# Dividing the attention sums amid the degree counts, and one projection with the root in it

## The diff under test

Seven things, nothing else:

1. VectorE's list in `middle` is written in another order. The three page operations stand ahead of the wait for the turned end sums; `types` stands behind `first_sums`; the ten line number operations stand ahead of the wait for the counts; the divisions of parts 0 and 1 stand behind the scan of the carries, those of parts 2 to 4 behind the run sums; the node's normalisation stands ahead of the last step of the counts; `m.norm` stands last, behind `split_pages`.
2. A part's division gets a fourth operation, which adds the upper half of the 256 channels to the lower, and TensorE sums a part with 8 matmuls in place of 16. These stand ahead of the counts' last transposes on TensorE.
3. ScalarE makes logarithm and exponential part by part.
4. The projection's batches are of 3 columns (9 batches, not 7), in both places that use it.
5. One matmul of 144 columns makes relation and root products; ScalarE copies the 48 root columns of a batch to `m.rooted` in a second copy, and VectorE's copy `rooted` with its wait is gone.
6. The transposes of the counts on TensorE and their copies on ScalarE stand amid the projection, behind batch 4 (`between`).
7. SP stores `inverse_table` amid the table's stores, behind the second of three pieces.

```diff
-    BATCHES = [range(b, min(b + 4, NB)) for b in range(0, NB, 4)]
+    BATCHES = [range(b, min(b + 3, NB)) for b in range(0, NB, 3)]
...
-        for j in (2, 4, len(self.BATCHES)):
+        for j in (3, 6, len(self.BATCHES)):
             sp.wait_ge(self.taken, j)
...
+            if j == 6:
+                between()
...
-                last = t.matmul(self.made_ps[j % 3][:, i * split:(i + 1) * split], x_t[:, b, :], weights[:, 0:split], start=True, stop=True)
+                last = t.matmul(self.made_ps[j % 3][:, i * outs:(i + 1) * outs], x_t[:, b, :], weights[:, :], start=True, stop=True)
             last.then_inc(self.products, 1)
-            for b in batch:
-                last = t.matmul(self.root_ps[:, b * FEATS:(b + 1) * FEATS], x_t[:, b, :], weights[:, split:], start=True, stop=True)
-        last.then_inc(self.rooted, 1)
+            if j == 4:
+                between()
...
+            a.activation(self.made[:, at, :], made[:, :, 0:split], ACT.Copy)
+            a.activation(m.rooted[:, at, :], made[:, :, split:], ACT.Copy).then_inc(self.taken, 1)
+            if j == 4:
+                between()
...
-        dve.wait_ge(self.rooted, 1)
-        v.tensor_copy(m.rooted[:, :, :].rearrange("p b f -> p (b f)"), self.root_ps)
...
+                for c in range(PARTS):
+                    pe.wait_ge(divided, c + 1)
+                    for i in range(FEATS // 2):
+                        last = t.matmul(node_sum_ps[:, part(c), :], m.ident[0:NP, 0:NP], rows[:, part(c), 1, i * FEATS:(i + 1) * FEATS], start=(i == 0), stop=(i == FEATS // 2 - 1))
+                last.then_inc(node_summed, 1)
...
+                for c in range(PARTS):
+                    act.wait_ge(rows_in[c], 16 * GROUP)
+                    a.activation(inverse[:, part(c), :], rows[:, part(c), 0, :], ACT.Ln).then_inc(logs, 1)
+                    act.wait_ge(logs, c + 1)
+                    a.activation(inverse[:, part(c), :], inverse[:, part(c), :], ACT.Exp, scale=-1.0).then_inc(inverted, 1)
...
+                def divide(parts):
+                    for c in parts:
+                        s_r, q = rows[:, part(c), 0, :], rows[:, part(c), 1, :]
+                        dve.wait_ge(inverted, c + 1)
+                        chain(v.tensor_tensor(s_r, s_r, inverse[:, part(c), :], ALU.mult))
+                        chain(v.tensor_tensor(q, q, inverse[:, part(c), :], ALU.mult))
+                        chain(v.scalar_tensor_tensor(q, s_r, -2.0, q, ALU.add, ALU.mult))
+                        v.tensor_tensor(q[:, :, 0:HALF_ROW], q[:, :, 0:HALF_ROW], q[:, :, HALF_ROW:], ALU.add).then_inc(divided, 1)
...
+                divide(range(0, 2))
                 dve.wait_ge(carry_turned, 1)
...
+                divide(range(2, PARTS))
```

More of the change, by code:

```diff
@@ L1070, in __init__ @@
         self.x_turned, self.x_ready, self.products = sem(f"x_turned{k}"), sem(f"x_ready{k}"), sem(f"products{k}")
[L1071 to L1072 removed]
+        self.taken, self.table_out = sem(f"taken{k}"), sem(f"table_out{k}")
+        self.turned_ps = [m.psum[i][0:FEATS, 0:3 * NP] for i in range(2)]
         self.made_ps = [m.psum[i][0:NP, :] for i in (2, 3, 6)]
[L1074 removed]
     def clear(self, pool):
@@ L1306, in _, with turn_whole @@
                 pe.wait_ge(next_ready, 1)
[L1307 to L1317, removed]
+                t.transpose(next_ps, next_t[:, 1:BLOCKS + 1], m.ident[0:RELATIONS, 0:RELATIONS]).then_inc(next_turned, 1)
+                def turn_whole():
+                    pe.wait_ge(whole_ready, 1)
+                    for r in range(RELATIONS):
+                        last = t.transpose(whole_ps[r], after[:, r, :], m.ident[0:BLOCKS, 0:BLOCKS])
+                    last.then_inc(whole_turned, 1)
+                project.products_of(pe, turn_whole)
             @block.scalar
@@ L1326, in _, with copy_counts @@
                                      facts_ps[i][h].rearrange("p (s r) -> p r s", r=128), ACT.Copy).then_inc(facts_back, 1)
[L1327 to L1336, removed]
+                for c in range(PARTS):
[3 more added lines that the diff above has]
+                    a.activation(inverse[:, part(c), :], inverse[:, part(c), :], ACT.Exp, scale=-1.0).then_inc(inverted, 1)
                 act.wait_ge(spread_ready, 1)
                 a.activation(t.root[:, :], t.mean[:, :], ACT.Sqrt).then_inc(root_ready, 1)
-                project.copies(act)
+                def copy_counts():
+                    act.wait_ge(whole_turned, 1)
+                    for h in range(2):
+                        a.activation(counts[:, 4 * h:4 * h + 4, :].rearrange("p r b -> p (r b)"), m.psum[4 + h][:, 0:4 * BLOCKS], ACT.Copy).then_inc(counts_ready, 1)
+                project.copies(act, copy_counts)
             @block.sync
@@ L1389, in _ @@
[L1389 to L1407, removed]
@@ L1408, in _ @@
-                chain(v.tensor_scalar(after[:, :, :], after[:, :, :], 1.0, None, ALU.max))
-                v.reciprocal(after[:, :, :], after[:, :, :]).then_inc(whole_ready, 1)
-                for c in range(PARTS):
-                    s_r, q = rows[:, part(c), 0, :], rows[:, part(c), 1, :]
-                    dve.wait_ge(inverted, c + 1)
-                    chain(v.tensor_tensor(s_r, s_r, inverse[:, part(c), :], ALU.mult))
-                    chain(v.tensor_tensor(q, q, inverse[:, part(c), :], ALU.mult))
-                    v.scalar_tensor_tensor(q, s_r, -2.0, q, ALU.add, ALU.mult).then_inc(divided, 1)
@@ L1418, in _ @@
-                dve.wait_ge(node_summed, 1)
-                chain(v.tensor_tensor(node_sum[:, :, :], node_sum_ps, m.node_has[:, :].unsqueeze(2).broadcast_to([NP, NB, FEATS]), ALU.mult))
-                chain(v.tensor_tensor(m.node_x[:, :, :], m.node_x[:, :, :], node_sum[:, :, :], ALU.subtract))
-                norm_vector(v, dve, chain, t, spread_ready, root_ready).then_inc(x_final, 1)
-                dve.wait_ge(counts_ready, 2)
[L1424 to L1428, removed]
@@ L1439, in _ @@
                 chain(v.tensor_scalar(m.spread[:, :], column_i[:, :, :].rearrange("p r f -> p (r f)"), feat_no[:, :], None, ALU.is_equal))
-                project.split_pages(dve, v)
+                dve.wait_ge(counted, 1)
+                for r in range(RELATIONS):
+                    chain(v.tensor_tensor_scan(run[:, :, r], keep, counts_ps[r], 0.0, ALU.mult, ALU.add))
+                v.tensor_copy(both[:, 0, :], run[:, 127, :]).then_inc(ends_ready, 1)
+                dve.wait_ge(ends_turned, 1)
@@ new lines, in _ @@
+                for i in range(2):
+                    chain(v.tensor_copy(last_t[:, i, :], ends_ps[i]))
+                chain(v.memset(carry_t[:, 0:1], 0.0))
+                v.tensor_tensor_scan(carry_t[:, 1:BLOCKS + 1], last_t[:, 1, :], last_t[:, 0, :], 0.0, ALU.mult, ALU.add).then_inc(carry_ready, 1)
+                divide(range(0, 2))
+                dve.wait_ge(carry_turned, 1)
+                chain(v.tensor_copy(carry[:, :], carry_ps))
+                for r in range(RELATIONS):
+                    chain(v.scalar_tensor_tensor(run[:, :, r], through[:, :], carry[:, r:r + 1], run[:, :, r], ALU.mult, ALU.add))
@@ new lines, in _ @@
+                divide(range(2, PARTS))
+                keep_next = m.keep[:, 1:129][:, ::-1]
+                for r in range(RELATIONS):
+                    chain(v.tensor_tensor_scan(after[:, r, ::-1], keep_next, run[:, ::-1, r], 0.0, ALU.mult, ALU.max))
+                chain(v.tensor_tensor_scan(back[:, ::-1], keep_next, keep_next, 1.0, ALU.mult, ALU.min))
+                v.tensor_scalar(heads[:, :], after[:, :, 0], m.keep[:, 0:1], None, ALU.mult).then_inc(heads_ready, 1)
+                dve.wait_ge(node_summed, 1)
@@ new lines, in _ @@
+                norm_vector(v, dve, chain, t, spread_ready, root_ready).then_inc(x_final, 1)
+                dve.wait_ge(next_turned, 1)
+                chain(v.tensor_copy(carry[:, :], next_ps))
+                for r in range(RELATIONS):
+                    chain(v.scalar_tensor_tensor(after[:, r, :], back[:, :], carry[:, r:r + 1], after[:, r, :], ALU.mult, ALU.max))
+                chain(v.tensor_scalar(after[:, :, :], after[:, :, :], 1.0, None, ALU.max))
+                v.reciprocal(after[:, :, :], after[:, :, :]).then_inc(whole_ready, 1)
@@ new lines, in _ @@
+                project.split_pages(dve, v)
+                dve.wait_ge(counts_ready, 2)
+                for r in range(RELATIONS):
+                    into = m.norm[:, :, :] if r == 0 else weighed[:, :, :]
+                    chain(v.scalar_tensor_tensor(into, types[:, 0:TABLE, :], float(r), counts[:, r, 0:TABLE].unsqueeze(2).broadcast_to(tabled), ALU.is_equal, ALU.mult))
+                    if r > 0:
+                        chain(v.tensor_tensor(m.norm[:, :, :], m.norm[:, :, :], weighed[:, :, :], ALU.add))
```

46 lines of the change are left out of this document (23 added, 23 removed).

## The computation

```python
def attention(feat, efeat, W_msg, b_msg, W_attn, b_attn, src, dst):
    e1 = (efeat @ W_msg + b_msg).reshape(E, 16, 16) * feat[src][:, :, None]
    e2 = (efeat @ W_attn + b_attn).reshape(E, 16, 16) * feat[src][:, :, None]
    attn = softmax of e2 over the edges of one dst
    return segment_sum(e1 * attn, dst).sum(axis=1)

def rgcn_conv(x, src, dst, edge_type, W, root, bias):
    msg = x[src] @ W[edge_type]
    cnt = zeros(nodes, 8).at[dst, edge_type].add(1.0)
    norm = 1.0 / maximum(cnt[dst, edge_type], 1.0)
    return segment_sum(msg * norm[:, None], dst) + x @ root + bias

x = layernorm(x + attention(...))
h = rgcn_conv(relu(rgcn_conv(x, ...W1, root1, b1)), ...W2, root2, b2)
out = layernorm(x + log_softmax(h))
```

## Baseline

| | |
|---|---|
| median of 3 runs | 2981.78 us (2974.8 to 2983.91) |
| profiled execution | 2982.52 us, of which the span from first to last instruction is 2980.7 us |
| granted clock of TensorE, mean | 0.929 |
| busy: TensorE, VectorE, ScalarE, POOL | 2419.6, 2482.3, 2035.5, 1879.7 us |
| last instruction of attention's block to the first of the next gather's | about 1720 to 1852.81 us of the span |

### Its profile

One profiled execution on the slowest core, in us unless ns is written; L12 is line 12 of the kernel. 1 busy time (PEld: TensorE's weight loads), 2 busy tenths in 40 slices (PEclk: granted clock), 3 DMA queues, 4 the chain that ended last, 5 costly groups with the idle time before them and its releaser, 6 DMA issues. The chain is left out here.

```text
span 2980.7 us, 39530 instructions
## 1 busy us (share of the span) xinstructions
PE 2419.6 (81%) x9272; PEld 1207.3 (41%) x9350; DVE 2482.3 (83%) x3354; ACT 2035.5 (68%) x5902; POOL 1879.7 (63%) x1796
## 2 busy tenths in 40 slices
PE   1278888888888888888888847999999579999991
PEld 1133434333333333443444446444444244444440
DVE  8389899999999899999999863888888648888884
ACT  0378888888888888888888631666666246666661
POOL 7777777777777777771111040777777157777743
PEclk9599999999999999999999955999999869999995
DMA  3233333323333333332222132444443133333320
GB/s 80 56 92 96 95 94 95 98 80 95 97 96 93 93 98 98 95 95 74 66 65 67 53 111 52 103 103 102 104 104 97 38 82 92 92 91 91 91 82 19
DMA packets 172400, 255.04 MB, mean 86 GB/s; under 512 B 48300, under 2 KB 120069, under 8 KB 172074
## 3 DMA queue, kind: packets, MB, share of 16 engines
q1 hardware_dynamic: 108096, 194.54, 19.8%
q0 software_dynamic: 64224, 59.61, 10.4%
HBM read 170.62 MB, written 83.27 MB: 85 GB/s over the span
## 5 line engine op out<-in xcount | busy, mean ns | idle before, releaser
L709 POOL DMA_INDIRECT record<-in_x,edge_in x757 | 869.4, 1149 | 230.7 <-issue 226.4
L1640 POOL DMA_INDIRECT got<-projected,message_at x720 | 695.0, 965 | 318.3 <-issue 218.1
L871 PE MATMUL banks<-pair,same_node 128*128 128x512 f32 x1722 | 819.1, 605 | 0.0
L776 ACT ACTIVATE pair<-banks,runs 128x32 f32<-128x32 f32 x3936 | 727.8, 336 | 71.0 <-PE banks L883 71.0
L1673 PE MATMUL banks<-hot,x_parts 128*128 128x512 bf16 x2730 | 644.1, 380 | 34.1 <-ACT hot L1707 29.3
L959 DVE TENSOR_TENSOR pair<-banks,runs 128x1536 f32<-128x1536 f32 x246 | 430.3, 1749 | 6.1 <-PE banks L892 5.4
L1673 PEld LDWEIGHTS banks<-hot,x_parts 128*128 128x128 bf16 x2808 | 276.3, 102 | 379.5 <-issue 122.1
L871 PEld LDWEIGHTS banks<-pair,same_node 128*128 128x128 f32 x1722 | 324.5, 194 | 257.9 <-issue 247.1
L1703 ACT ACTIVATE distance<-layer_facts,minus_line 128x1024 bf16<-128x1024 f16 x312 | 341.0, 1140 | 25.1 <-DMA layer_facts<-fact_table 21.9
L1773 DVE SCALAR_TENSOR_TENSOR typed<-layer_facts,group_no,banks 128x512 f32<-128x512 uint8 x312 | 232.6, 747 | 138.2 <-PE banks L1681 131.0
L724 POOL DMA_INDIRECT runs<-records,facts x123 | 140.4, 1141 | 297.8 <-DVE pair L959 268.1
(11 more groups left out here) (336 smaller groups left out, 3003.5 us busy)
## 6 DMA issues: line engine op xcount, KB each, us to landing
layer_facts<-fact_table SPq DMA_DIRECT2D x156, 512.0 KB, 3.6
row_sums<-stored SPq DMA_DIRECT2D x123, 256.0 KB, 2.0
records<-record SPq DMA_DIRECT2D x32, 816.0 KB, 4.6
row_facts_at<-row_table SPq DMA_DIRECT2D x123, 128.0 KB, 2.9
row_peaks<-run_rows SPq DMA_DIRECT2D x123, 128.0 KB, 2.7
record<-in_x,edge_in POOLq DMA_INDIRECT x806, 2.4
got<-projected,message_at POOLq DMA_INDIRECT x720, 2.5
edge_in<-in_edges SPq DMA_DIRECT2D x32, 216.0 KB, 3.8
```

The lines of the kernel that those rows point to most:

```text
L709: pool.indirect_dma_start(m.record[t][:, c, X_AT:X_AT + FEATS], None, d.x, bass.IndirectOffsetOnAxis(m.edge_in[t][:, c, FEATS:FEATS + 1], ...
L776: last = a.activation(pair[u1][:, s, f, :, :].rearrange("p c o -> p (c o)"), made[:, (f - low) * 2 * FEATS:(f - low + 1) * 2 * FEATS], ACT ...
L871: last = t.matmul(sums_ps[:, :], same_first[v][:, :] if s == 0 else same[v][:, :], pair[v][:, s, :, :, :].rearrange("p i c o -> p (i c o)" ...
L1640: pool.indirect_dma_start(got[i][:, s, :], None, m.projected[k], bass.IndirectOffsetOnAxis(m.message_at[:, n, s:s + 1], 0)).then_inc(got_i ...
```

## On the chip

Run time went down by 1.2%.

The changed kernel takes 2949.4 us (median of 4 runs, 2943.73 to 2953.35) against 2982.85 of the kernel before (4 runs, 2974.8 to 2988.84): ratio 0.988, 95% interval 0.9861 to 0.99. The profiled execution took 2950.33 us with a span of 2948.5.

The account below looks back on a forecast made before the run. One long chain over VectorE and TensorE in `middle` bounds it. The block ends 31.8 us earlier (including 24.0 to x_final, 6.7 in the projection), plus 1.3 in the second projection: 33.1 off 2982.52, forecast 2949, range 2940 to 2958.

Parts of the forecast that it names:

- Start and divisions: VectorE in `middle`: carries' scan ends 1.0 us earlier, a part's division takes 5.3, 26.5 for five; x_final 24.0 earlier.
- The two short waits: VectorE's short waits within the 10.2 us of counts down to `count_next_t`; divisions cover them, but they were left in the sum.
- Are the rows there: Last part's gathered rows are inverted by ScalarE at 1773.5 us, before VectorE comes at 1775.1 at the earliest.
- the rival on held gathers: Ten gathers beside divisions could take 2753 ns each, landing the last part 18 us later: total 2963; chance 0.04.
- The median that I set against it: Median gather in attention beside a busy VectorE is 947 ns, as in `middle`; cited against gathers being held.
- the Trainium skill's drain: ScalarE table switch: 1380 ns drain beside each 1283 ns load, 2.66 us a switch, would make the sum 1 to 5 us worse.
- Projection: TensorE in `middle`: 21.1 us from x_final to its end, count transposes included, against 27.8 before; another 6.7 saved.
- a product of 144 columns costs between 0.465 and 0.52: TensorE's joint relation and root product in the projection; 0.52 us taken, 0.465 if loading weights paces it.
- The added wait: TensorE waits for `whole_ready` after five batches, reached at 1808.2 us; VectorE's reciprocal ends at 1806.95, a margin of 1.2.
- The second projection: Later block's projection: page loads become the bound, landing 2.6 us after issue at 2414.6; gain 1.3, between 0 and 3.9.

Follow-up runs that it names:

- e1: Class Projection of the change alone (batches of 3, one 144-column product, second copy) in the kernel before: stage 122.1 us against 130.8, ratio 0.9949.
- e2: Half addition and 8 instead of 16 matmuls a part, alone in the kernel before: stage 122.8 us against 130.8, ratio 0.9973.
- e3: New projection and half addition together in the kernel before, old order of the lists: stage 113.8 us against 130.8, ratio 0.9949.
- e4: Changed kernel with count transposes and their copies put back ahead of the projection: stage 109.0 us against 98.2, median 2956.53.
- e5: Changed kernel with ScalarE's logarithms and exponentials in the old groups, 4 table loads not 10: stage 104.4 us against 98.2, median 2960.12.
- e6: Changed kernel without the half addition, 16 matmuls a part on TensorE: stage 101.8 us against 98.2, median 2953.33.
- e8: Kernel before with batches of 3 columns (9, not 7), root matmuls still apart: projection 28.13 us against 27.65, stage 131.4 against 130.8.
- e7: Changed kernel with the half addition in the last two parts only: stage 95.6 us against 98.2, median 2949.61 against 2949.4.

## Review

### Why the prediction was right

- *The path.* 2949 was forecast and 2949.4 measured. The stage was one chain over VectorE and TensorE, and the terms add: e1, e2 and e3 show the projection (8.8) and the sums (8.0) apart and together; e4, e5 and e6 show what three single steps are worth once the rest stands, 10.8, 6.2 and 3.6 (each taken out of the finished kernel, so these three need not add up to anything). The earlier `first_sums`, the place of `m.norm` and that of SP's `inverse_table` store were not tried alone.
- *Start and divisions.* Timed from the stage's start, the scan of the carries ended 1.6 earlier (I took 1.0 of 0 to 2.7), a part cost 5.28 (5.3) and `x_final` came 25.7 earlier (24.0). The two short waits that I had left in the sum are indeed covered, 0.9 of the difference.
- *Are the rows there.* They were, but with 2.1 us to spare: the rival on held gathers was true in its mechanism and small, 5.2 us over ten gathers and not 18. The median that I set against it says little of gathers beside back-to-back divisions: most of those took 1.22, the longest 2.53. e5 shows the per-part tables right: the Trainium skill's drain (ScalarE: Activation LUTs, What ACT_TABLE_LOAD costs) is in none of the rows, where the next instruction starts 0.01 or 0.02 after the load.
- *Projection.* The step "a product of 144 columns costs between 0.465 and 0.52" is the term that was mis-sized: 0.577 from batch to batch. The product itself cost less than the 0.52 that I took, 0.48; a third of the switch, 0.10, comes on top (e8), and the sum had no term for it, only what of it lay in the 0.465 of a batch of four. TensorE took 22.2 from `x_final` to its end, not 21.1. `x_final` came 1.7 earlier than forecast, so the two partly cancel: that the total lies 0.4 from the forecast is in part luck.
- *The added wait.* The margin before the count transposes was 2.5, not 1.2; without the step 10.8 us would be lost (e4).
- *The second projection.* 1.1 instead of 1.3, but by another end: the page loads landed 1.2 after their issue, not 2.6, and then SP's stores, not VectorE's split, closed the block (VectorE ended at 2386.18, the next load came at 2388.19). The seven traces with the new projection gave 68.9 to 69.5 for this block, before and e2 with the old one 70.2 and 71.3: that it is shorter is shown, and its size only to within about a microsecond.

### What to carry to other kernels

Look for work that waits behind a chain it does not depend on, and put it where that chain waits for its inputs; then check the order of the other engines' lists too, since here 10.8 of the 32.7 us are lost when one step of TensorE's list stands where it waits for the old chain (e4). Where two engines share a reduction, split it so that both end together: leaving all of it to TensorE (e6), or halving it in every part as the changed kernel does, cost 6 and 3 us of the stage against a split by how much time each part has (e7). An engine with time to spare may repeat a set-up cost, as ScalarE's table loads here, if the first result comes sooner for it.

### What was not expected of the hardware

- A gather that meets a division is held until the operation that VectorE is running ends, and then takes 0.82 us more. The first of the ten began at 1754.56, beside the scan of the carries; the division's first operation began before that scan had ended (1754.81 against 1754.88), and the gather ended at 1757.09, 0.83 behind that operation's end (1756.26): 2.53 us, against 0.95 alone. The next ended at 1758.61, 0.82 behind the end of the next operation (1757.79). The last began 0.11 behind the start of an operation of 1.49 us and ended 0.81 behind its end: 2.19. In the changed kernel and e4 to e7 all 33 gathers that were running when an operation of a division ended finish 0.81 to 0.83 us behind that end. So what a gather loses depends on where in an operation it begins: most began 0.4 before the end and lost 0.27, and the long first one follows the same rule. The Trainium skill (SBUF — State Buffer, SBUF: two separate sides) says that an operation with two inputs in SBUF and a POOL operation that reads SBUF lock each other out for a whole instruction; on POOL's side these rows agree with it; that VectorE is held in turn they do not show, since an operation takes 1.49 beside a gather (1756.30) and without one (1780.24).
- Splitting the same 25 transposes, products and root matmuls into 9 in place of 7 batches costs TensorE 0.5 us with nothing to wait for (e8): a change from one group of matmuls to the next is not free, here 0.24 us for each batch more.
